# First FFN with its rank-32 factors kept apart, in a two-layer decoder on eight cores, with biases, penalties and cleared buffers handled otherwise and new orders

**Profile.** The page is one execution under the profiler, slowest core; times in us unless marked ns, Lnnn a source line. Parts: engine busy times, 40 slices in busy tenths (PEclk is TensorE's granted clock), DMA queues, the critical chain, the costliest instruction groups (busy, mean ns, idle before and its releaser), DMA issues.

```text
span 165.6 us, 3213 instructions; the slowest of 8 cores (165.2 to 165.6 us)
## 1 busy us (share of the span) xinstructions
PE 138.9 (84%) x1016; PEld 91.2 (55%) x1016; DVE 127.0 (77%) x431; ACT 112.4 (68%) x295; POOL 62.5 (38%) x101
## 2 busy tenths in 40 slices
PE   0087997999999999999999999988867288849973
PEld 0076763574734544555588688876645144426862
DVE  1629999999989677507284755468999999999991
ACT  3454889577784754685888799999757385636441
POOL 6115667501160000003833611134262546757920
PEclk9999999999999999999999999999999957995999
DMA  4998000000000000000000000000000000000003
GB/s 86 274 257 291 11 2 4 4 0 1 4 4 3 1 4 4 6 4 0 4 0 0 4 2 0 0 4 2 0 0 0 0 0 4 2 0 0 2 0 127
DMA packets 3024, 4.60 MB, mean 28 GB/s; under 512 B 1024, under 2 KB 2208, under 8 KB 3008
## 3 DMA queue, kind: packets, MB, share of 16 engines
q1 hardware_dynamic: 3008, 4.40, 9.4%
HBM read 3.80 MB, written 0.52 MB: 26 GB/s over the span
## 4 chain that ended last, share of the span: by engine, by line
PE 62%; DVE 21%; ACT 6%; POOL 4%; issue 4%; DMA 2%; POOLq 1%; DVEq 0%; ACTq 0%
PE bank L803 5%; PE bank L626 5%; PE bank L641 5%; PE bank L622 5%; PE bank L686 4%; PE bank L602 4%; PE bank L494 4%; PE bank L598 4%; DVE wide L1065 3%; PE bank L477 3%; DVE n_st L246 2%; POOL k_own L330 2%; PE bank L486 2%; PE bank L748 2%; DVE bias_pen L326 2%
## 5 line engine op out<-in xcount | busy, mean ns | idle before, releaser
L262 POOL TENSOR_TENSOR n_rs<-n_ve,neg_half 128x2 f32<-128x2 f32 x28 | 20.2, 726 | 72.0 <-DVE n_ve L257 68.2
L1271 ACT ACTIVATE probs<-bank 120x512 f32<-120x512 f32 x32 | 17.5, 607 | 10.9 <-PE bank L626 10.9
L990 DVE TENSOR_REDUCE nm<-bank 128x4 f32<-128x480 f32 x32 | 19.3, 647 | 2.6 <-PE bank L602 2.6
L272 ACT ACTIVATE xn<-x,n_nb,n_rs 128x128 f32<-128x128 f32 x40 | 17.7, 498 | 3.0 <-DVE n_nb L266 2.8
L803 PE MATMUL bank<-guT,xT 128*128 128x352 f32 x32 | 14.3, 600 | 1.9 <-ACT xT L1196 1.9
L1196 ACT COPY xT<-bank 128x256 f32<-128x256 f32 x24 | 8.9, 376 | 8.4 <-PE bank L477 8.3
L246 DVE BATCH_NORM_STATS2 n_st<-x 128x6 f32<-128x128 f32 x48 | 11.4, 279 | 0.3
L803 PEld LDWEIGHTS bank<-guT,xT 128*128 128x128 f32 x32 | 7.5, 250 | 6.4 <-issue 3.0
L626 PE MATMUL bank<-q_own,kT 32*128 32x512 f32 x64 | 9.1, 640 | 0.0
L1426 POOL TENSOR_TENSOR x<-x,all_rows 128x256 f32<-128x256 f32 x12 | 8.9, 757 | 0.2 <-DVE xn L279 0.2
L641 PEld LDWEIGHTS bank<-probs,vbd 120*32 120x32 f32 x256 | 6.5, 109 | 4.1 <-issue 2.5
(11 more groups left out here) (214 smaller groups left out, 388.5 us busy)
## 6 DMA issues: line engine op xcount, KB each, us to landing
all_late<-in_all_late SPq DMA_DIRECT2D x1, 755.0 KB, 9.8
all_rows<-in_all_rows SPq DMA_DIRECT2D x1, 576.0 KB, 7.3
all_early<-in_all_early SPq DMA_DIRECT2D x1, 515.5 KB, 6.2
x<-in_x SPq DMA_DIRECT2D x4, 128.0 KB, 5.1
ctx<-in_ctxT SPq DMA_DIRECT2D x1, 512.0 KB, 9.1
out<-x SPq DMA_DIRECT2D x4, 128.0 KB, 2.1
all_first<-in_all_first SPq DMA_DIRECT2D x1, 256.5 KB, 3.1
gu_high<-in_gu_high SPq DMA_DIRECT2D x1, 256.0 KB, 8.8
```

The source lines that it names most:

```text
L262: pool.tensor_tensor(self.rs[:, g, :], self.ve[:, g, :], self.half[:], ALU.pow).then_inc(self.rstd_ready, 1)
L272: last = act.activation(out[:, b, :], x[:, b, :], ACT.Identity, bias=self.nb[:, g, b:b + 1], scale=self.rs[:, g, b:b + 1])
L990: dve.tensor_reduce(nm[:, g, b, HPG * i:HPG * (i + 1)], banks.of["peak", u][:, 0:HPG * LC].rearrange("p (h k) -> p h k", h=HPG), AX.X, ALU ...
L1271: act.activation(probs[:, j % 2, 4 * i:4 * i + 4, :].rearrange("p h q -> p (h q)"), banks.of["score", u][0:LC, :], ACT.Exp, scale=float(HD ...
```

**Old kernel.**

- time, median of 3 runs: 167.51 us (167.39 to 167.64)
- the profiled execution's own time: 167.4 us
- its span, slowest core: 165.6 us
- spans of the 8 cores: 165.2 to 165.6 us
- PE (TensorE matmuls) busy: 138.9 us, 84%
- DVE busy: 127.0 us, 77%
- ACT busy: 112.4 us, 68%
- POOL busy: 62.5 us, 38%
- chain that ended last: PE 62%, DVE 21%, ACT 6%, POOL 4%, issue 4%, DMA 2%

**Task.**

```python
x = x + _L0_attn_ref(_layernorm(x), ...)       # convolution by FFT, gelu gates
x = x + _L0_xattn_ref(_layernorm(x), ctx, ctx, mask, ...)   # 16 heads of 8, 120 keys
x = x + _L0_ffn_ref(_layernorm(x), ...)
x = x + _L1_attn_ref(_layernorm(x), ...)       # one head, distance bias
x = x + _L1_xattn_ref(_layernorm(x), ctx, ...) # linear attention, elu + 1
x = x + _L1_ffn_ref(_layernorm(x), ...)        # FP4 quantised in blocks of 16

def _L0_ffn_ref(x, U1, V1, b1, U2, V2, b2):    # D_MODEL, D_FF, RANK = 128, 512, 32
    P = jnp.einsum('bsd,dr->bsr', x, U1)
    H = jax.nn.gelu(jnp.einsum('bsr,rf->bsf', P, V1) + b1)
    Q = jnp.einsum('bsf,fr->bsr', H, U2)
    return jnp.einsum('bsr,rd->bsd', Q, V2) + b2
```

**Patch.** The first FFN takes U1 (repeated four times across its columns) to the rank-32 product of each group, ScalarE (ACT) copies that to `one`, and four matmuls of 32 rows each, one on each quarter of TensorE's rows, make the hidden layer; the product U1 V1 and its copy go, as does the load of the two factors by themselves. DVE clears four of the eight `vbd` buffers. The biases are split in two steps on 128 partitions, where the upper halves of float32 words are read as bf16, and the three transfers go. DVE writes one room of penalties, and three transfers within SBUF copy it. All the orders and bank numbers are new. Cut to its core:

```diff
-        turn_on.30@6 turn_raw.31@0 ffn_hidden.0@3521 turn_on.31@7 turn2.1@4 kv_sums.0@3 project.3@0
-        ffn_hidden.1@5674 turn2.2@2 lows.0@1 lows.1@0 ffn_out.0@5 ffn_hidden.2@6742 ffn_out.1@1 turn2.3@0
-        lows.2@5 ffn_hidden.3@6742 ffn_out.2@3 turn3.0@0 kv_sums.1@1 turn3.1@5 features.0@6 lows.3@7
...
+        turn_on.20@5 turn_on.21@7 project.1@3 ffn_ranks.0@6 turn_raw.30@1 project.2@4 ffn_hidden.0@2573
+        weigh.31@0 turn_weight.0@6 turn_raw.31@1 turn2.1@4 turn_on.30@2 lows.0@5 turn_on.31@0 ffn_ranks.1@7
+        ffn_out.0@3 turn2.2@1 ffn_hidden.1@2456 ffn_ranks.2@7 project.3@0 lows.1@3 ffn_hidden.2@1245 ffn_out.1@0
+        kv_sums.0@6 turn3.0@7 turn2.3@3 lows.2@1 features.0@2 ffn_ranks.3@4 ffn_out.2@0 ffn_hidden.3@5736
...
+        value_clears.4 value_clears.5 value_clears.6 value_clears.7 phases.0 state_weights phases.1 phases.2
+        exponents phases.3 phases.4 phases.5 phases.6 phases.7 stats0.0 moments0.0 oscillations guard0.0
+        shift0.0 stats0.1 moments0.1 guard0.1 shift0.1 stats0.2 products.0 moments0.2 y_cos.0 products.1
...
-        load_ranks load_late load_gu_high load_gu_low place_parts place_shifts.00 place_shifts.01
+        load_late load_gu_high load_gu_low copy_room.0 copy_room.1 place_shifts.00 copy_room.2 place_shifts.01
...
+def high(ap):
+
+    return ap.bitcast(BF16).rearrange("p (n h) -> p n h", h=2)[:, :, 1]
...
+LATE = [(n, P) for n in ("woT", "aWT", "xWqT", "xWkT", "xWvT", "xWoT", "dist", "V2", "U1", "V1")]
...
+    rest, parts, ones = sb("b_rest", [P, len(SPLIT) * P]), sb("b_parts", [P, len(SPLIT) * P]), sb("ones", [P, P], BF16)
...
-            def rank_product():
-                out = banks.take(pe, "uv", 0, (uv_ready, 1))
-                pe.wait_ge(ranks_loaded, 16)
-                pe.matmul(out[:, 0:FC * P], ranks[:, 0:P], ranks[:, P:(1 + FC) * P], start=True,
-                          stop=True).then_inc(uv_made, 1)
-
             turn2 = transpose("turn2", n2, lambda g: xn[:, g], xT2_ready)
+
+            def ffn_ranks(g):
+                by_feature("rank", g, (ranks_ready, g + 1), xT2_ready, w["U1"], xT[:, g])
 
             def ffn_hidden(g):
                 outs = [banks.take(pe, ("h", f), g, (h_ready, FC * g + f + 1)) for f in range(FC)]
-                if g == 0:
-                    pe.wait_ge(uv_ready, 1)
-                pe.wait_ge(xT2_ready, g + 1)
+                pe.wait_ge(ranks_ready, g + 1)
                 for f, out in enumerate(outs):
-                    pe.matmul(out[:, 0:W], uv[:, f * P:(f + 1) * P], xT[:, g], start=True, stop=True).then_inc(h_made, 1)
+                    at = slice(f * RANK, (f + 1) * RANK)
+                    pe.matmul(out[:, 0:W], w["V1"][at, :], one[at, g], start=True, stop=True,
+                              tile_position=(f * RANK, 0)).then_inc(h_made, 1)
...
+                pe.matmul(paired(out[:, 0:W]), ones[:], seqs(high(parts[:, 3 * P:4 * P])), start=True, stop=False)
...
+            def value_clears(i):
+                own.mark(dve.memset(vbd[:, i, :], 0.0), "value_clears", i)
...
-            def pen_room(r):
+            def pen_room():
                 dve.wait_ge(penT_ready, 1)
-                dve.tensor_copy(bias_pen[:, r], penT[:].unsqueeze(1).broadcast_to([P, NH, P])).then_inc(pen_spread, 1)
+                dve.tensor_copy(bias_pen[:, ROOMS - 1], penT[:].unsqueeze(1).broadcast_to([P, NH, P])).then_inc(pen_spread, 1)
...
-                both = w["all_rows"][0:1, at:at + len(SPLIT) * P]
+                both = w["all_rows"][:, at:at + len(SPLIT) * P]
                 if k == 0:
                     dve.wait_ge(rows_loaded, 16)
-                    dve.memset(ones[:], 1.0)
-                    step = dve.tensor_copy(part[:, 0, :], both)
+                    dve.wait_ge(first_loaded, 16)
+                    own.mark(dve.scalar_tensor_tensor(rest[:], high(both), w["peel"][:, 0:1], both, ALU.mult, ALU.add),
+                             "biases")
                 else:
-                    dve.wait_ge(*own.done("biases", k - 1))
-                    if k % 2 == 0:
-                        step = dve.tensor_copy(part[:, k // 2, :], rest[:])
-                    else:
-                        step = dve.tensor_tensor(rest[:], both if k == 1 else rest[:], part[:, k // 2, :], ALU.subtract)
-                own.mark(step, "biases", k)
+                    dve.wait_ge(*own.done("biases"))
+                    dve.scalar_tensor_tensor(parts[:], high(rest[:]), w["peel"][:, 1:2], rest[:], ALU.mult,
+                                             ALU.add).then_inc(biases_split, 1)
...
-                if i == 0 and j == 1:
-                    act.wait_ge(uv_ready, 1)
...
-            def uv_copy():
-                act.wait_ge(uv_made, 1)
-                act.copy(uv[:], bank("uv", 0, FC * P)).then_inc(uv_ready, 1)
+            def rank_copy(g):
+                act.wait_ge(*columns.done("rank", g))
+                act.copy(one[:, g], bank("rank", g)).then_inc(ranks_ready, 1)
...
-                pool_own.mark(pool.memset(parts[:], 0.0), "parts_zeros")
+                pool_own.mark(pool.memset(ones[:], 0.0), "ones_zeros")
+                pool.wait_ge(*pool_own.done("ones_zeros"))
+                pool.memset(ones[0:3, :], 1.0).then_inc(half_set, 1)
 
             def value_zeros(i):
                 pool_own.mark(pool.memset(vbd[:, i, :], 0.0), "value_zeros", i)
 
             def value_ones():
-                for i in range(B):
+                for i in range(B // 2):
                     pool.wait_ge(*pool_own.done("value_zeros", i))
+                pool.wait_ge(*own.done("value_clears", B - 1))
...
+            def copy_room(r):
+                sp.wait_ge(pen_spread, 1)
+                sp.dma_start(bias_pen[:, r], bias_pen[:, ROOMS - 1]).then_inc(room_copied[r], 16)
+
             def place_shifts(g, b):
                 j = GB * g + b
                 sp.wait_ge(nT_ready, g + 1)
-                if j == 0:
-                    sp.wait_ge(pen_spread, ROOMS)
+                if j < ROOMS - 1:
+                    sp.wait_ge(room_copied[j], 16)
+                elif j == ROOMS - 1:
+                    for r in range(ROOMS - 1):
+                        sp.wait_ge(room_copied[r], 16)
...
-            def place_parts():
-                sp.wait_ge(*own.done("biases", 4))
-                sp.wait_ge(*pool_own.done("parts_zeros"))
-                for i in range(3):
-                    sp.dma_start(parts[i:i + 1, :], part[:, i, :]).then_inc(parts_placed, 16)
...
+        "peel": -np.float32(np.arange(P)[:, None] > np.arange(2)[None, :]),
...
+        "V2": np.tile(i["L0_ffn_V2"], (FC, 1)), "U1": np.tile(i["L0_ffn_U1"], (1, FC)),
+        "V1": i["L0_ffn_V1"].reshape(RANK, FC, P).transpose(1, 0, 2).reshape(P, P),
```

More of the change, by code:

```diff
@@ L70 @@
[L70 to L74, removed]
@@ L85 @@
[L85 to L89, removed]
-    "vector": """
[L91 to L128, removed]
@@ new lines @@
+        inverse.1@1 keys.0@3 finals.0@2 gates.1@5 spectra.2@6 mixes.1@4 turn0.2@7 keys.1@0 turn0.3@1 pen_turn@3
+        any_rows@2 gates.2@5 inverse.2@6 finals.1@4 turn1.0@7 mixes.2@3 queries.0@1 spectra.3@6 finals.2@4
+        peaks.00@7253 gates.3@1 inverse.3@0 peaks.01@6417 turn1.1@2 mixes.3@5 queries.1@0 values.0@3 finals.3@6
+        peaks.10@2540 turn_shifts.0@1 peaks.11@3761 turn1.2@2 values.1@5 queries.2@4 scores.00@0327
+        peaks.20@5461 values.2@0 turn_shifts.1@3 weigh.00@2 scores.01@7534 peaks.21@6120 turn1.3@7 turn_raw.00@5
@@ new lines @@
+        weigh.01@3 scores.10@4671 turn_shifts.2@2 queries.3@3 turn_raw.01@0 values.3@5 peaks.30@4236
+        scores.11@0751 turn_on.00@4 turn_on.01@2 kv_rows.0@3 peaks.31@6042 weigh.10@7 weigh.11@5 turn_raw.10@1
+        scores.20@3607 turn_on.10@4 project.0@5 turn_shifts.3@2 turn_raw.11@1 scores.21@3425 weigh.20@6
+        scores.30@0713 weigh.21@4 scores.31@2560 turn_raw.20@7 turn_on.11@1 turn2.0@4 turn_raw.21@3 weigh.30@2
+        turn_on.20@5 turn_on.21@7 project.1@3 ffn_ranks.0@6 turn_raw.30@1 project.2@4 ffn_hidden.0@2573
@@ new lines @@
+        weigh.31@0 turn_weight.0@6 turn_raw.31@1 turn2.1@4 turn_on.30@2 lows.0@5 turn_on.31@0 ffn_ranks.1@7
+        ffn_out.0@3 turn2.2@1 ffn_hidden.1@2456 ffn_ranks.2@7 project.3@0 lows.1@3 ffn_hidden.2@1245 ffn_out.1@0
+        kv_sums.0@6 turn3.0@7 turn2.3@3 lows.2@1 features.0@2 ffn_ranks.3@4 ffn_out.2@0 ffn_hidden.3@5736
+        feature_rows.0@1 turn3.1@2 energies.0@4 lows.3@0 kv_rows.1@5 turn3.2@7 ffn_out.3@3 features.1@6
+        turn_e.0@2 features.2@0 turn_weight.1@3 self_out.0@4 energies.1@7 turn_weight.2@1 kv_rows.2@2
@@ new lines @@
+        feature_rows.1@6 energies.2@0 turn_e.1@3 turn3.3@4 kv_rows.3@5 kv_sums.1@7 turn4.0@2 self_out.1@4
+        lin_queries.0@6 feature_rows.2@3 features.3@0 turn_e.2@2 energies.3@4 turn_weight.3@5 turn_weight.4@6
+        numerators.0@0 feature_rows.3@7 self_out.2@2 turn4.1@3 turn_e.3@4 lin_queries.1@3 self_out.3@2
```

(103 more changed lines are left out.)

64 lines of the change are left out of this document (6 added, 58 removed).

**Outcome.** The kernel now needs 1.8% more time.

The kernel after takes 170.31 us (169.44 to 171.46, 4 runs) against 167.56 us (167.39 to 167.64) for the one before, a ratio of 1.0185 (95% interval 1.0163 to 1.0208). The ratio leaves out the run of 169.44 us, in which the cores of one die ended over 1% later than those of the other, at a lower clock. The kernel is slower by 2.7 us, and its runs and cores scatter: the eight cores of before lay within 0.4 us of each other, now they are 4.8 us apart.

What follows compares the result with a forecast made beforehand. It took TensorE as the bound up to about 100 us and DVE from 112 us; 1.2 + 0.8 + 0.8 + 0.4 = 3.2 us saved gave 164.3 us, between 162.2 and 166.6 us.

Steps and rivals of the forecast that it cites:

- strongest way to the other side: First FFN: added copy stalls full ScalarE, and TensorE idles until its clock falls before 132 us; 168.5 us, 0.08 for slower.
- The DVE-bound end passes it on: From 112 us DVE is the bound, and the whole 3.2 us saved earlier was to reach the kernel's end.
- The first FFN's 1.2 us: Hidden layer by rank-32 product and quarter-row matmuls: 3.0 us of TensorE saved, 1.2 counted because ScalarE becomes the bound.
- The 0.8 us for the product of the factors: Dropping the product U1 V1 saves TensorE 0.84 us, of which 0.8 us was counted.
- The early part: Terms up to the end of the scores: opening, DVE's relief and product of the factors, 2.0 us counted.
- 0.4 for the opening: The opening chain of phases loses the statistics that stood in it, about 0.4 us.
- 0.8 for DVE's relief: Fewer room copies and bias steps free 4.5 us where DVE is full; 0.8 counted, TensorE having some 2 us idle.

**Why the prediction was wrong.**

The prediction was 164.3 us, faster by 3.2; the kernel took 170.31 us, slower by 2.7.

**The main cause was left to the side.** The sum had no term for TensorE's clock. The prediction named, as its strongest way to the other side and with 0.08 for slower, a stall of ScalarE in the first FFN together with a clock that falls earlier than at 132 us, with 168.5 us. No stall made that FFN longer (18.4 us before and after); the clock did fall, and cost more. What counted was not that it fell earlier but what it fell on. In the kernel before it was halved (1.2 instead of 2.4 GHz) on all cores from about 131 to 138 us, over the first of the four sets of gate and up products of the last, FP4 quantised FFN (and on seven of them again for 3.4 us from 148 or 149 us on). In the kernel after TensorE idles about as much between 112 and 132 us, 7.2 us against 7.0, but its waits there are 1.8 us at most where one of 3.8 us had been, and the clock fell first at 124 us on three cores, near 130 us on four and at 136 us on one. On six of eight cores it read 0.57 to 0.79 of full between 137 and 145 us and caught the second set, whose eight products took 4.08 to 5.03 us; on core 7, at full clock, they took 2.60.

Core 3 lost the full clock nowhere else: it ended after 166.0 us and core 7 after 163.6 us, and these 2.4 us are what its eight products took longer. Core 4, the slowest, ended after 168.4 us. Its last result came 4.7 us after that of core 7: 0.6 were there by the end of the scores, 0.6 came with a halving from 124.4 to 131.3 us, 2.3 with the second set, and 1.2 behind the last gating, with a halving at 155.2 us in which twelve products took 2.40 instead of 1.57 us; five cores had that late one. The metric takes the slowest core.

With nothing added but products whose results are thrown away, ahead of TensorE's waits, the clock read full on all cores between 122 and 145 us, their spans came to 163.5 to 164.5 us, and the kernel took 166.34 us, 4.0 us less. The Trainium skill, page "TensorE: Matmul & The Clock Gate", section "What's actually happening", says that a hardware monitor gates the array's clock by how busy TensorE has been, between 1.2 and 2.4 GHz; the trace agrees, with 5.03 against 2.60 us for the same eight products, and with a full clock once the waits were filled.

**"The DVE-bound end passes it on" failed as a step.** The prediction had whatever is saved earlier reach the end, and took the end to be DVE's alone, whatever TensorE's clock. While the halving fell on the first set of products this was true: that set took 4.99 us in the kernel before, and with its waits filled, and the clock full on six of its eight cores, that kernel took 168.20 us, no less than 167.56, and its last gating ended where it had (155.04 against 155.13 us). It was true of the new orders too: core 7 of the kernel after, whose first set took 5.03 us, ends within 0.1 us of a core of the filled kernel that kept the full clock. It was not true of the second set. A halving there cost 1.4 to 2.4 us up to the last gating in the new orders, and in the old ones 0.6 to 0.8 us, on two cores of the filled kernel before on which the clock fell at 139 us. So it is not the halving as such that costs, but where it falls. Further, the new last step is longer by itself: from the end of linear attention to the last result it takes 28.4 us at full clock against 26.9 before. The loss lies behind the last gating, 9.6 us against 8.3, and it belongs to the new order of the last step: with the end of every engine's order put back alone, that piece took 8.3 us again (the kernel then took 171.27 us, for it lost more ahead of the last step). Only the filled kernel shows what the change is worth with the clock taken out: 1.1 us less than the kernel before, and 1.9 us less than that kernel with its waits filled, not 3.2.

**The first FFN's 1.2 us did not come.** The estimate was a product of 256 columns of 0.43 us and four quarter-row ones of 0.54 us a group, together 0.97 for the 1.73 us of the full-row products. On the chain of waits they took 0.56 and 0.64 us, so that about 0.5 us a group were to be had, not 0.76. The Trainium skill, page "TensorEngine Tiling (Array Packing)", section "Theoretical Speedup", allows up to four times for a dimension of 32 or less; the trace shows 1.73 / 0.64 = 2.7 for the quarter-row products alone. And the sum treated the saved time as if TensorE could use it. From the last exponentials to the last addition of the FFN the kernel took 18.4 us before and 18.4 us after. The form puts two more hand-overs between TensorE and ScalarE into each group. With the form alone put into the kernel before, in its old orders, that stretch took 21.5 us, TensorE's busy time fell from 19.85 to 16.3 of 20 us with ScalarE at 15.3, and the kernel took 171.55 us, 4.1 us more than before. There nobody was the bound; the hand-overs were. The prediction had ScalarE become the bound, and of the kernel after that is half true: the chain of waits through the stretch, 18.0 of 18.4 us on TensorE before, has 10.7 us on TensorE and 7.5 us on ScalarE, which is busy 17.2 of the 18.4 us. The new orders make up for the hand-overs and for no more. From there to the end of linear attention the new kernel gained another 0.4 us (34.5 against 35.0), which no run puts down to the form.

**The 0.8 us for the product of the factors did not come either, in the old orders.** With it removed there, the last exponentials ended at 82.78 us against 83.17, a difference as small as that between cores.

**The early part came to about its sum, but not shown term by term.** 2.0 us were counted up to the end of the scores (0.4 for the opening, 0.8 for DVE's relief, 0.8 for the product). The last exponentials end 2.2 to 2.8 us sooner, at 81.0 (core 4) and 80.4 us (core 7) against 83.2. DVE's room copies fell from 3.0 to 0.7 us and its bias steps from five to two, 1.56 us together, as counted. How much of the lead is DVE's relief and how much the new order was not run apart, and since the term for the product gave nothing in the old orders, the nearness of the total is in part luck.
